# Own token tiles first, the second stage's weights into the token tiles' buffers, and a new split of the weight sums

### What is the reference?

```python
xn = layernorm(x)
x = x + attention(xn) + ffn(xn)

def attention(h):
    q = rmsnorm(rope((h @ Wq_c) @ Wq_up))            # 16 heads of 128
    k, v = rmsnorm(rope(h @ Wk)), h @ Wv             # one head, window of 512
    ck = rmsnorm(h.reshape(b, t // 16, 16 * 2048) @ W_comp)   # a key per 16 tokens
    ao = attend(q, ck, ck) + attend(50 * tanh(q k / 50), v)
    return (ao by 4 groups @ Wg) @ Wo

def bitlinear(x, w):                                 # the FFN: gate_up, silu(a) * b, down
    scale_w = mean(abs(w))                           # over the whole weight
    return quant_act(x) @ (clip(round(w / scale_w), -1, 1) * scale_w)
```

### Which lines change?

The own tiles (8 to 15) are now normalised first, then 4 to 7, then 0 to 3 (`TO`), and keys and values follow in the order `KO`; the queries are multiplied from the sixth tile on, beside the rest. The buffers of the incoming tiles (`xt`) and one of the normalised ones (`xnf0`) stay allocated through the second stage: the second piece of the compression weights (`wcp1`) and the query weights (`wqup`) are fetched into them while the first stage is still on. VectorE sums 28 tiles instead of 32 in the first stage, 6 instead of 8 in the second, 32 as before in the third, 18 instead of 16 in the fourth; ScalarE sums 16 halves instead of 8 in the second. The rotation angles are computed at the ninth tile instead of the second.

```diff
-PPV = [0, 32, 40, 72, 88]
-PPA = [0, 32, 40, 72, 80]
+PPV = [0, 28, 34, 66, 84]
+PPA = [0, 32, 48, 80, 88]
...
+    xt_b = _sb(xl, nc, "xt", [128, 2 * C], side="right")
+    xnf0 = _sb(xl, nc, "xnf0", [128, C], side="right")
+    wqup, wcp1 = xt_b[:].bitcast(BF16), xnf0[:].bitcast(BF16)
...
+    TO = list(range(8, 16)) + list(range(4, 8)) + list(range(4))
+    KO = list(range(4, 12)) + list(range(4))
...
-                if i == 2:
                     g.dma_start(out=wkv[:], in_=dram["wkv"]).then_inc(s_wkv, 16)
-                if i == 6:
+                if n == 3:
                     g.dma_start(out=wqc[:], in_=dram["wqc"]).then_inc(s_wqc, 16)
-                if i == 12:
+                if n == 11:
                     g.dma_start(out=wcp0[:], in_=dram["wcomp"][:, 0:4096]
                                 ).then_inc(s_wcp[0], 16)
+            g.wait_ge(s_ki, QT)
+            g.wait_ge(s_cx, QT)
+            g.dma_start(out=wcp1, in_=dram["wcomp"][:, 4096:8192]).then_inc(s_wcp[1], 16)
+            g.wait_ge(s_nm, NVT)
+            g.dma_start(out=wqup, in_=dram["wqup"]).then_inc(s_wqup, 16)
...
-                if i > NOT:
-                    turn_k1(i - NOT - 1)
-                if i >= 5:
-                    keys_values(i - 5)
-                if i >= 13:
-                    queries(i - 13)
-            turn_k1(QT - 1)
-            queries(3)
-            keys_values(NKV - 1)
-            for k in range(4, 8):
-                queries(k)
+                if 1 <= n <= QT:
+                    turn_k1(n - 1)
+                if 1 <= n <= NKV:
+                    keys_values(n - 1)
+                if 5 <= n < 13:
+                    queries(n - 5)
...
-                for n in range(2):
+                for n in range(2 if i < 12 else 1):
                     pp_sum_v(v, tiles.pop(0))
...
-            g.dma_start(out=wcp[1][:], in_=dram["wcomp"][:, 4096:8192]).then_inc(s_wcp[1], 16)
-            g.dma_start(out=wqup[:], in_=dram["wqup"]).then_inc(s_wqup, 16)
             for kk in range(2, 8):
...
-                if u % 2:
-                    pp_sum_a(a, tiles.pop(0))
+                pp_sum_a(a, tiles.pop(0))
...
-                if u % 2:
+                if u % 2 and u >= 5:
                     pp_sum_v(v, tiles.pop(0))
```

More of the change, by code:

```diff
@@ L244, in _program @@
     ph1 = es.enter_context(ExitStack())
-    xt = [_sb(ph1, nc, f"xt{i}", [128, C]) for i in range(2)]
+    xt = [xt_b[:, C * i:C * (i + 1)] for i in range(2)]
     xn_tm = [_sb(ph1, nc, f"xntm{i}", [128, C], BF16) for i in range(2)]
-    xnf = [_sb(ph1, nc, f"xnf{i}", [128, C]) for i in range(2)]
+    xnf = [xnf0, _sb(ph1, nc, "xnf1", [128, C])]
     k1i = _sb(ph1, nc, "k1i", [128, C], I16)
@@ L267, in _program @@
     k3, v3 = heads(k_f[:], NKV), heads(vaug[:], NKV)
-    NOT = NVT - QT
+    TO = list(range(8, 16)) + list(range(4, 8)) + list(range(4))
+    KO = list(range(4, 12)) + list(range(4))
     s_xt = [sem("s_xt0"), sem("s_xt1")]
@@ L289, in _ @@
         def _(g):
[L290 to L295, removed]
+            for n, i in enumerate(TO):
+                if n >= 2:
+                    g.wait_ge(s_nm, n - 1)
+                g.dma_start(out=xt[n % 2], in_=dram["x_tm"][128 * i:128 * (i + 1), :]
+                            ).then_inc(s_xt[n % 2], 16)
+                if n == 1:
                     g.iota(iot[:], [[1, 32]], base=0, channel_multiplier=0,
                            allow_small_or_imprecise_dtypes=True).then_inc(s_iota, 1)
-                if i == 2:
                     g.dma_start(out=wkv[:], in_=dram["wkv"]).then_inc(s_wkv, 16)
-                if i == 6:
+                if n == 3:
                     g.dma_start(out=wqc[:], in_=dram["wqc"]).then_inc(s_wqc, 16)
-                if i == 12:
+                if n == 11:
                     g.dma_start(out=wcp0[:], in_=dram["wcomp"][:, 0:4096]
                                 ).then_inc(s_wcp[0], 16)
+            g.wait_ge(s_ki, QT)
[3 more added lines that the diff above has]
+            g.dma_start(out=wqup, in_=dram["wqup"]).then_inc(s_wqup, 16)
         @block.tensor
@@ L313, in turn, with turn_x @@
                 mm.then_inc(done, 1)
-            def turn_x(i):
-                if i < NOT:
-                    t.wait_ge(s_nm, i + 1)
+            def turn_x(n):
+                if n < QT:
+                    t.wait_ge(s_cx, n + 1)
                 else:
-                    t.wait_ge(s_cx, i - NOT + 1)
+                    t.wait_ge(s_nm, n + 1)
                 for b in range(2):
-                    if i:
-                        t.wait_ge(s_ex, 2 * (i - 1) + b + 1)
-                    turn(xn_tm[i % 2], b, tp[b], s_tx)
+                    if n:
+                        t.wait_ge(s_ex, 2 * (n - 1) + b + 1)
+                    turn(xn_tm[n % 2], b, tp[b], s_tx)
             def turn_k1(j):
@@ L330, in turn_k1, with keys_values @@
                     turn(k1b, b, tp[2 + b], s_tk)
-            def keys_values(kt):
-                u = kt // 2
-                if kt == 0:
+            def keys_values(n):
+                m, kt = n // 2, KO[n]
+                if n == 0:
                     t.wait_ge(s_wkv, 16)
-                if kt % 2 == 0 and u >= 2:
-                    t.wait_ge(s_kve, 2 * (u - 1))
-                t.wait_ge(s_ex, 2 * (kt + 5))
+                if n % 2 == 0 and m >= 2:
+                    t.wait_ge(s_kve, 2 * (m - 1))
+                t.wait_ge(s_ex, 2 * (n + 1))
                 for c in range(NCH):
-                    mm = t.matmul(pkv[u % 2][:, 256 * (kt % 2):256 * (kt % 2 + 1)],
+                    mm = t.matmul(pkv[m % 2][:, 256 * (n % 2):256 * (n % 2 + 1)],
                                   xnT3[:, c, KV0 + 128 * kt:KV0 + 128 * (kt + 1)],
@@ L343, in keys_values @@
                                   start=c == 0, stop=c == NCH - 1)
-                if kt % 2:
+                if n % 2:
                     mm.then_inc(s_kvm, 1)
@@ L352, in queries @@
                     t.wait_ge(s_qce, k - 1)
-                t.wait_ge(s_ex, 2 * (NOT + 4 * (th + 1)))
+                t.wait_ge(s_ex, 8 * (th + 1))
                 for c in range(NCH):
@@ L361, in _ @@
             t.wait_ge(s_idn, 16)
-            for i in range(NVT):
-                turn_x(i)
-                if i == 2:
+            for n in range(NVT):
+                turn_x(n)
+                if n == 2:
                     t.wait_ge(s_cv, 1)
@@ L368, in _, with out_xn @@
                              stop=True).then_inc(s_ct, 1)
-                if i > NOT:
-                    turn_k1(i - NOT - 1)
-                if i >= 5:
-                    keys_values(i - 5)
-                if i >= 13:
-                    queries(i - 13)
-            turn_k1(QT - 1)
-            queries(3)
-            keys_values(NKV - 1)
-            for k in range(4, 8):
-                queries(k)
+                if 1 <= n <= QT:
[4 more added lines that the diff above has]
+                    queries(n - 5)
         @block.scalar
         def _(a):
-            def out_xn(i):
+            def out_xn(n):
+                i = TO[n]
                 for b in range(2):
-                    a.wait_ge(s_tx, 2 * i + b + 1)
+                    a.wait_ge(s_tx, 2 * n + b + 1)
                     a.copy(xnT3[:, 8 * b:8 * (b + 1), 128 * i:128 * (i + 1)],
@@ L400, in spill_k1, with out_kv @@
                             ).then_inc(s_k1s[j % 2], 16)
[L402 to L406, removed]
+            def out_kv(m):
+                kt = KO[2 * m]
+                a.wait_ge(s_kvm, m + 1)
+                src = pkv[m % 2][:].rearrange("p (k o d) -> p k o d", k=2, o=2)
+                a.copy(k3[:, kt:kt + 2, :], src[:, :, 0, :]).then_inc(s_kve, 1)
+                a.copy(v3[:, kt:kt + 2, 0:128], src[:, :, 1, :]).then_inc(s_kve, 1)
             def out_qc(k):
@@ L424, in _ @@
             deviation(0)
[L425 to L438, removed]
-                    a.copy(k1b[:], k1i[:]).then_inc(s_kb, 1)
[L440 to L447, removed]
-                for n in range(2):
+            for n in range(NVT):
+                if n + 1 < NVT:
+                    deviation(n + 1)
+                if n < QT:
+                    a.wait_ge(s_nm, n + 1)
+                    if n >= 2:
+                        a.wait_ge(s_tx, 2 * (n - 1))
+                    a.copy(xn_tm[n % 2][:], xnf[n % 2][:]).then_inc(s_cx, 1)
+                if n:
+                    out_xn(n - 1)
+                if n < QT:
+                    a.wait_ge(s_ki, n + 1)
+                    if n:
+                        a.wait_ge(s_tk, 2 * n)
+                    a.copy(k1b[:], k1i[:]).then_inc(s_kb, 1)
+                if 1 <= n <= QT:
+                    out_k1(n - 1)
+                if 2 <= n <= QT + 1:
+                    spill_k1(n - 2)
+                if 3 <= n <= 13 and n % 2:
+                    out_kv((n - 3) // 2)
+                if 6 <= n <= 13:
+                    out_qc(n - 6)
+                for m in range(2):
```

(34 more changed lines are left out.)

### What did one profiled run look like?

One profiled execution on the slowest core, in us unless ns is written; L12 is line 12 of the kernel. 1 busy time (PEld: TensorE's weight loads), 2 busy tenths in 40 slices (PEclk: granted clock), 3 DMA queues, 4 the chain that ended last, 5 costly groups with the idle time before them and its releaser, 6 DMA issues. The chain is left out here.

```text
span 2430.5 us, 31876 instructions; the slowest of 8 cores (2410.4 to 2430.5 us)
## 1 busy us (share of the span) xinstructions
PE 1990.3 (82%) x11804; PEld 1094.6 (45%) x11804; DVE 1491.1 (61%) x1567; ACT 808.6 (33%) x1011; POOL 199.5 (8%) x312
## 2 busy tenths in 40 slices
PE   0134646397978899899999999999999767799997
PEld 0123423386867764444444444444444323344443
DVE  4677358565656534566676666766766767644552
ACT  2356525565656532123333333332111343000000
POOL 0000000000000000011101011010000022111110
PEclk9966877699989999999999999999999899899999
DMA  7999584789989978688888888887542497755451
GB/s 245 283 301 294 178 172 139 175 212 209 226 203 225 215 224 287 251 290 293 284 294 289 303 285 296 284 298 257 182 156 87 168 315 276 267 195 193 182 209 64
DMA packets 91738, 565.59 MB, mean 233 GB/s; under 512 B 10946, under 2 KB 11202, under 8 KB 34882
## 3 DMA queue, kind: packets, MB, share of 16 engines
q1 hardware_dynamic: 42514, 298.25, 34.8%
q0 software_dynamic: 42160, 219.17, 32.9%
q10 hardware_dynamic: 6912, 46.14, 5.6%
HBM read 575.06 MB, written 44.04 MB: 255 GB/s over the span
## 5 line engine op out<-in xcount | busy, mean ns | idle before, releaser
L1356 PE MATMUL pu<-k1r,wgut 128*128 128x512 bf16 x2048 | 452.5, 379 | 0.0
L1356 PE MATMUL pg<-k1r,wgut 128*128 128x512 bf16 x2048 | 452.5, 379 | 0.0
L1356 PEld LDWEIGHTS pu<-k1r,wgut 128*128 128x128 bf16 x2048 | 200.4, 98 | 241.7
L1356 PEld LDWEIGHTS pg<-k1r,wgut 128*128 128x128 bf16 x2048 | 200.3, 98 | 241.2
L915 PE MATMUL pw<-wob,wg_b 128*128 128x256 bf16 x2048 | 259.5, 283 | 52.2 <-DMA wg_b<-wgt 39.2
L203 DVE TENSOR_REDUCE ppcol<-ppv 128x1 f32<-128x2048 f32 x88 | 198.7, 2280 | 109.7 <-DMA ppv<-wgu 109.5
L915 PEld LDWEIGHTS pw<-wob,wg_b 128*128 128x128 bf16 x2048 | 201.5, 101 | 83.7 <-issue 56.1
L1534 PE MATMUL pd<-k,wdt 128*128 128x512 bf16 x960 | 211.2, 381 | 11.5 <-DVE hq L1606 11.5
L1372 ACT ACTIVATE gst<-hst 128x1024 f32<-128x1024 f32 x52 | 55.0, 1057 | 467.3 <-DVE hst L1428 467.3
L311 PE MATMUL tp<-identb,xntm 128*128 128x128 bf16 x256 | 30.5, 308 | 189.8 <-ACT xnT L386 105.2
L1391 DVE TENSOR_SCALAR wgut<-wgu_i 128x2048 bf16<-128x2048 int32 x128 | 157.0, 1227 | 23.2 <-DVE wgu_i L1386 22.8
(11 more groups left out here) (213 smaller groups left out, 2346.1 us busy)
## 6 DMA issues: line engine op xcount, KB each, us to landing
wguf<-wgu SPq DMA_DIRECT2D x128, 1024.0 KB, 7.3
ppv<-wgu SPq DMA_DIRECT2D x88, 1024.0 KB, 11.8
wdf<-wd POOLq DMA_DIRECT2D x64, 1024.0 KB, 9.2
wdf<-wd SPq DMA_DIRECT2D x64, 1024.0 KB, 7.8
ppa<-wgu ACTq DMA_DIRECT2D x40, 1024.0 KB, 8.4
wob<-wo POOLq DMA_DIRECT2D x32, 1024.0 KB, 12.2
h_spill<-hst POOLq DMA_DIRECT2D x52, 512.0 KB, 4.7
hq<-h_spill POOLq DMA_DIRECT2D x52, 512.0 KB, 7.0
```

What stands on the lines that cost most here:

```text
L1356: mm = t.matmul(heads(bank[:, 512 * th:512 * (th + 1)], 4), wgu_t[k % NWT][:, 128 * c:128 * (c + 1)], k1r4[:, 4 * th:4 * (th + 1), c, :], ...
```

### How long did it take before?

| | |
|---|---|
| time, median of 3 runs | 2444.29 us (2441.7 to 2446.79) |
| the profiled execution's own time | 2432.02 us |
| its span, slowest core | 2430.5 us (all cores 2410.4 to 2430.5) |
| TensorE busy | 1990.3 us, 82% |
| VectorE busy | 1491.1 us, 61% |
| ScalarE busy | 808.6 us, 33% |
| DMA, mean | 565.59 MB, 233 GB/s |

### Did it help?

Change in run time: -1.3%.

The changed kernel takes 0.9866 of the time of the kernel before (95% interval 0.9848 to 0.9883): about 2412 us against 2444, 33 us less. The median of four runs is 2413.53 us (before, likewise four runs: 2444.41 us). In some executions of these kernels the cores of one die run slower, whatever the kernel; ratios leave those out. The profiled execution took 2411.16 us, its span is 2409.6 us.

What follows compares the result with a forecast made beforehand. Transfers were taken to bound the first stage, followed by a tail and a wait for query weights. From 2444 us, minus 49 gained, plus 8 lost, came 2403; it predicted 2402 us, range 2385 to 2424.

Steps and rivals of the forecast that it cites:

- the tail: End of the first stage, behind the last tile: only its transposes and copies remain, an estimated 7 us.
- the transfers set the pace up to the last normalisation: First stage: DMA queues set the pace; bytes hardly change, so the last normalisation stays at about 254 us.
- the query weights would land about 20 us after issue: Start of the second stage: query weights, issued earlier with less queued ahead, land in about 20 us instead of 28.3.
- the first query sum: VectorE's first sum over squares of queries, second stage: at about 278 us instead of 327, which gives 49 us.
- The loss in the second stage: Second stage: ScalarE sums a half tile in every unit, so each reload is wanted one unit later; 4 us loss.
- The loss in the fourth stage: Fourth stage: two more tiles on VectorE, 7.1 us to landing over two buffers, up to 7 us; put at 4.
- The way to a slower time: TensorE stretches eight first-stage steps by about 6 us each, later stages lose 15: about 2458 us; chance of slower 0.04.

### Why was the prediction right, and where its sizes were off?

The time is 33 us less by the ratio, the median of the runs is 2413.53 us; forecast were 2402 us, 42 less, with a range from 2385 to 2424. The direction and the mechanism were right, and the gain was put 9 us too high.

The main cause is the new order of the tiles (with the projections beside the tiles, and the rotation angles later, which was not tried by itself). Before, 39.7 us passed from the last normalisation to the second stage, with the DMA queues at a share of 0.25, because the queries of the own tiles, which came last, could only be multiplied then. TensorE's last step of that tail, core 1:

```profile
278.00 13.97 PE L355 MATMUL pqc<-xnT,wqc_s 128*128 128x512 bf16 x64 [0.70 <-ACT qcs L411]
```

With the own tiles first these matmuls run beside the other tiles, while TensorE waits for data, and with the order alone the tail was 14.9 us. The order alone, with weights fetched late and sums split as before, took 28 us off the kernel (a single execution); with the new split of the sums as well it was 27 us (ratio 0.9887, 0.9866 to 0.9908). The early fetch took off 15 us when it was put into the old order by itself; in the new order it added about 5 us by the ratios, whose intervals overlap. The new split of the sums added nothing (0.9868 of the old time without it, 0.9866 with it).

Point by point:

- That the transfers set the pace up to the last normalisation, and that the change leaves this as it is, was right: forecast were 254 us, the last normalisation ended at 255.7 us on the slowest core, as on the slowest core before (255.8), with the DMA queues at a share of 0.95 from 220 to 240 us.
- That the query weights would land about 20 us after issue, not 28.3, was right: 18.0 us on that core, at 274.2 us.
- The step that failed is the tail: "only its transposes and copies remain, an estimated 7 us", so that the landing of the query weights, and not the tail, would set the first query sum, at 278 us. The second stage began 27.9 us after the last normalisation (median of the cores), on the slowest core at 280.4 us, 6 us after the weights had landed. I had counted what TensorE and ScalarE do for the last tile and left out that ScalarE sums weight tiles in the same queue of instructions, ahead of the last copies, from one buffer whose reload runs beside the weights that the change fetches at that very moment. The reload took 12.3 us to landing (median), and ScalarE waited 17.4 to 19.3 us per core. With the fetch taken out, the reload took 7.0 us, the waits were 2.5 to 3.9 us, and the tail was 11.6 us. With these sums moved to a later stage instead, the last copy was done 3 us after the end of the last normalisation (core 2), but the second stage still began only 20.3 us after its start, when the query weights had landed, and the first query sum came at 275.4 us. The Trainium skill says in "DMA: Bandwidth & Descriptors", section "Issuing engines are not separate DMA queues", that transfers started from ScalarE, SyncE or GpSimd run on the same 16 DMA engines and interleave. The landing times of the reload, 12.3 and 7.0 us, agree with it.
- Hence the first query sum came at 287.1 us on the slowest core and not at 278: 40 us earlier than the 327.1 us that I forecast from, not 49. By the medians of the cores it is 40 us too (282.9 against 322.9).
- The loss in the second stage was mis-sized: 4 us forecast, 8.6 measured (132.5 us against 123.9). The reason given, ScalarE's waits for reloads, was there: with the old split the stage took 123.8 us and ScalarE had no such wait, where the changed kernel shows 15.0 us of them on core 0. But the split with the weights fetched late cost only 4 us (127.9); the other half came with the early fetch, in a way that stays open.
- The loss in the fourth stage, 4 us forecast, did not come: 122.4 us against 123.1. Two more tiles on VectorE fit beside TensorE's matmuls, which take most of that stage (110.3 us from the first to the last, in both kernels). That the 8 us of loss forecast for both stages came to 8.6 is thus luck.
- The way to a slower time, TensorE's steps stretched by two transposes and two projections, did not occur: TensorE was busy 14.2 of 20 us at most before the last normalisation (core 0), and this came no later than before.

The stretches add up only against a second profiled execution of the kernel before (2437.07 us): the first query sum comes 44 us earlier, the second stage takes 9 us and the third 3 us more, and the fourth stage begins 30 us earlier (857.3 us against 887.5), against the 33 us of the ratio. Against the first (2432.02 us), which I forecast from, it begins only 18.5 us earlier, since in that quick execution the third stage took 433.4 us, 9 less than after the change.

### What carries over to other kernels?

Moving work from behind the last transfer to beside the transfers is worth most of what the tail held, here some 28 us where it held 40; find it by a low DMA share ahead of a barrier. Two gains at one boundary don't add up: the order alone gave 28 us and the early fetch alone 15, both together 32, since the fetch hides a wait and lengthens the waits of other engines. Before weights are fetched early, look at which other transfers run at the same time, and at what stands behind them in the order of their engine. Sums that are only filler can go into another stage: that brought the second stage 8 us forward here and cost 4 in the fourth stage. To put them behind the last copies was not tried.

### What did the runs show of the hardware that was not expected?

With ScalarE's last sums moved away, all engines had finished the first stage by 260.3 us (core 2), but the second began at 271.76, 1.1 us after GpSimd's transfer of the query weights had landed (1.1 to 1.2 us on every core). It was the same with the old split of the sums put back: there too the second stage began 1.1 to 1.2 us after that landing on all eight cores. The barrier at the end of a stage thus did not pass while that transfer was under way, although no instruction waited for its semaphore, and on core 2 the first matmuls of the second stage, which don't need these weights, came after 15 us in which TensorE stood still. An early fetch from GpSimd's queue shortens the wait behind such a barrier, but here it did not reach over it.

A transfer issued from ScalarE did reach over. In the changed kernel, core 0, ScalarE issues its last reload before the barrier:

```profile
277.74 0.34 ACTq L210 DMA_DIRECT2D ppa<-wgu  x1
...
280.36 1.28 ACT L682 ACT_TABLE_LOAD   x1 [0.27 <-PEq L284]
```

```profile
DMA to landing us min/median/max: 6.5/6.5/6.5
```

It landed at 284.2 us, 3.9 us after the second stage had begun; on all eight cores that landing was 2.1 to 3.9 us behind the start of the stage. Whether it is the queue that makes the difference, or how the program ends GpSimd's part of a stage, no run shows.
